# A transformer layer on one core: the output projection from f32 to 16-bit parts, its weight's parts made inside the heads, the bias moved out of the opening, and a new order behind the heads

## The chip, the cores and the metric

The kernel runs on one core of a Trainium2 chip. The metric is the device time of one launch in microseconds (us). The engines are TensorE (PE: matmuls; its weight loads are shown as PEld), VectorE (DVE), ScalarE (ACT), GpSimd (POOL) and SyncE (SP, which here only issues DMAs). They run their own instruction lists and wait for each other through semaphores.

## The reference

One layer on 2048 tokens of 128 channels, all in f32: causal attention with 16 heads of 64 and a relative bias that is clipped at a distance of 16, output projection with bias, residual and layernorm, then a gated feed-forward part (width 352) whose inputs and weights are rounded to 4-bit values in blocks of 16, residual and layernorm.

```
q, k, v = x Wq[h], x Wk[h], x Wv[h]
scores  = q k^T / 8 + rel_table[clip(j - i, -16, 16) + 16, h],  -inf where j > i
out     = concat over heads of softmax(scores) v        # 2048 x 1024
x1      = layernorm(x + out @ Wp + bp)                  # Wp 1024 x 128
h       = silu(fp4(x1) fp4(w_gate)^T) * (fp4(x1) fp4(w_up)^T)
result  = layernorm(x1 + fp4(h) fp4(w_down)^T)
```

## The kernel before

Each engine has a list of instructions that is written out in Python, in five functions at the end of the kernel. Between an opening and a part behind the heads they all call `steps`, which goes through 16 heads of 20 slots.

**Heads.** A slot covers a group of keys for a chunk of 256 queries; groups are 384, 896 or 1024 columns wide. In a slot PE makes the scores (L554, L555, f16 products of q and k in two parts), fills a piece of the next head's row maxima (L518, L523) and runs `weigh` (L576, L579, L581) for the group four slots earlier. ACT takes the exponentials (`exps`, L671), and the high f16 half of the group one slot earlier (`prob_high`, L678); POOL makes the low half two slots behind (`prob_low`, L699). DVE adds the bias band (L657, L660), reduces the maxima (L718) and normalises finished outputs (L739). `weigh` multiplies the halves with v's halves in three f16 products: high with v_hi, low with v_hi, high with v_low. It waits for `prob_low` of its group before the first of them.

One PSUM bank, `misc`, is passed round by a table per kind of head: in some slots it holds a projection of q and k for a coming head ("proj", PE L492 and L502, then ACT's qk_hi L597 and DVE's qk_lo L705), v ("v", ACT L607), turned maxima ("mt") or a turned output ("tr"). "tr" turns a pair of finished heads to channels by tokens (PE L589), and DVE's `keep_out` copies it to SBUF as f32 (L647). The next user of the bank waits for the one before. The four pieces of a pair come in slots 7, 12 and 17 of an odd head and slot 5 of the next even one. In slot 6 of each head POOL also splits the weights of the head after next (`split_w`, L690, L691, L694). Some odd heads have the rounding of the feed-forward weights on DVE beside all this.

**Output projection.** `attend(c, first, end)` adds, for the 512 tokens of chunk c, the products of head pairs first to end: an f32 matmul for each pair and each 128 tokens (L846; the profile shows two passes for each), and with the last pair four products with the identity that add x and the bias (L852). In head 15 the eight pairs of chunk 0 stand in slots 3, 4, 6, 8, 9, 11, 13 and 15, and at slot 18 DVE takes the chunk's statistics (`stats_x`, L913, L916). The bias bp is added to all of x once, on POOL, in the opening (L1275), after both bp and Wp have come in through ACT's DMA queue.

**Opening.** x and the weights come in, are scaled by units drawn from their largest values and split into f16 parts. DVE makes the units of Wq and Wk (`w_units`, L1573 to L1580) after five of head 0's maxima; POOL splits weights, fills a zeroed buffer (L1272), adds bp (L1275) and makes the low part of v (`v_rest`, L625). SP then stores v (`load_v`), reloads q and k (`shuffle`) and turns the maxima through memory (`write_max`, `spread_max`).

**Behind the heads.** The rest is four chunks of tokens in an order that is written out for each engine: `attend`, `stats_x`, `root` (ACT), `centre` (DVE), `norm_x` (ACT), `scale_x`, `clamp_x` (ACT), `round_x` and `factor_x` (POOL) make the 4-bit x, `turn_x` and `gate_up` (L893, L894) are PE's, `silu` (ACT) and `gated` (DVE) make h, `hid_scales`, `divide_hid` (POOL, L1126), `clamp_hid`, `round_hid` (L954, L957) and `scale_hid` (POOL, L1137) round it, `turn_hid` (L1045) and `project_down` (L1064, with x by L1066) finish on PE, and `stats_z`, `root`, `centre`, `norm_z` are the last layernorm. The last four groups of `weigh` of head 15 are spread among them.

## Time and profile before

| what | value |
|---|---|
| median of three runs | 836.91 us (835.81 to 837.65) |
| profiled execution | 835.33 us, its span 833.5 us |
| mean granted clock of TensorE | 0.981 of full speed |
| busy: PE, DVE, ACT, POOL | 775.3, 666.8, 676.2, 662.8 us |
| opening, up to gapless scores | about 55 us |
| heads | about 55 to 740 us, 43 to 44 us each |
| behind the heads | about 740 to 833.5 us |

The span is the time between the first and last instruction in the trace; the profiled execution took 1.8 us more. Busy times overlap, so they don't add up to the span, and what a change is worth is read from the stretch in which it lies. The clock is that which the throttle granted to TensorE, as a share of its full speed of 2.4 GHz; the lower of its two levels is half of it.

### The profile page before, as it was taken

How to read it: one execution, taken by the hardware profiler on the slowest of the kernel's cores; microseconds unless marked ns; L12 is line 12 of the kernel's file. 1: busy time of each engine (PE TensorE's matmuls, PEld its weight loads, DVE VectorE, ACT ScalarE, POOL GpSimd, SP SyncE). 2: the span in 40 equal slices, each digit the busy share in tenths (PEclk: the TensorE clock that was granted, in tenths of full speed). 3: DMA queues.
4: the chain of work that ended last, by engine and by line, in shares of the span. 5: the costliest groups of instructions: out<-in, count | busy, mean ns of one | idle time of the engine just before them, and what ended most of it. 6: DMA issues, size and time to landing. Idle time of an engine off the chain costs nothing.

```text
span 833.5 us, 27726 instructions
## 1 busy us (share of the span) xinstructions
PE 775.3 (93%) x11092; PEld 632.5 (76%) x11092; DVE 666.8 (80%) x1548; ACT 676.2 (81%) x868; POOL 662.8 (80%) x428
## 2 busy tenths in 40 slices
PE   5689999999999999999999999999999999999875
PEld 3357777878788788878887777877877778998664
DVE  5798899888987888779878988798788886248984
ACT  5578888888788888988888888888888888877674
POOL 6478888979798898888878988898879799863442
PEclk9699999999999999999999999999999999999987
DMA  7551211213131212131304040312213120000000
GB/s 215 143 135 34 77 48 50 72 41 81 40 82 40 76 47 75 46 76 36 86 8 113 8 112 9 91 30 58 64 41 81 40 79 8 3 2 2 1 26 26
DMA packets 68682, 47.99 MB, mean 58 GB/s; under 512 B 43692, under 2 KB 54028, under 8 KB 68556
## 3 DMA queue, kind: packets, MB, share of 16 engines
q1 hardware_dynamic: 67168, 45.35, 20.9%
q8 instruction: 91, 1.49, 0.8%
q10 hardware_dynamic: 1388, 0.85, 0.4%
q14 instruction: 35, 0.29, 0.1%
HBM read 11.36 MB, written 1.15 MB: 15 GB/s over the span
## 4 chain that ended last, share of the span: by engine, by line
PE 62%; DVE 19%; DMA 6%; issue 5%; POOL 3%; SPq 2%; ACT 2%; ACTq 0%; DVEq 0%; POOLq 0%
PE max_scores L518 11%; PE scoresT L554 10%; PE scoresT L555 9%; PE out_acc L576 6%; PE out_acc L581 6%; DVE max_parts L718 6%; PE out_acc L579 6%; PE misc L492 3%; PE max_scores L846 3%; DMA score_operands<-max_scratch 2%; POOL probs_parts L699 2%; PE misc L502 2%; DMA score_operands<-qk_lo 2%; DVE qk_lo L705 2%; DMA max_scratch<-max_rows 1%
## 5 line engine op out<-in xcount | busy, mean ns | idle before, releaser
L699 POOL TENSOR_TENSOR probs_parts<-probs,probs_parts 128x1024 f16<-128x1024 f32 (+1 forms) x320 | 586.2, 1855 | 91.8 <-ACT probs_parts L678 90.6
L718 DVE TENSOR_REDUCE max_parts<-max_scores 128x1 f32<-128x512 f32 (+3 forms) x578 | 371.0, 653 | 63.6 <-PE max_scores L523 29.8
L671 ACT ACTIVATE probs<-scoresT 128x1024 f32<-128x1024 f32 (+1 forms) x320 | 286.2, 894 | 90.1 <-DVE scoresT L660 50.3
L678 ACT ACTIVATE probs_parts<-probs 128x1024 f16<-128x1024 f32 (+1 forms) x320 | 295.3, 923 | 0.0
L554 PE MATMUL scoresT<-score_operands 128*128 128x256 f16 (+1 forms) x1152 | 261.7, 266 | 6.2 <-DMA score_operands<-max_scratch 6.2
L555 PE MATMUL scoresT<-score_operands 128*128 128x256 f16 (+1 forms) x1152 | 255.0, 266 | 0.0
L576 PE MATMUL out_acc<-v_head,probs_parts 128*128 128x65 f16 x2176 | 235.2, 192 | 2.6 <-POOL probs_parts L699 0.6
L579 PE MATMUL out_acc<-v_head,probs_parts 128*128 128x65 f16 x2176 | 235.5, 192 | 0.0
L581 PE MATMUL out_acc<-v_head,probs_parts 128*128 128x64 f16 x2176 | 234.9, 194 | 0.0
L518 PE MATMUL max_scores<-score_operands 128*128 128x512 f16 (+3 forms) x640 | 216.6, 351 | 19.4 <-DVE max_parts L718 15.4
L576 PEld LDWEIGHTS out_acc<-v_head,probs_parts 128*128 128x128 f16 x2176 | 205.3, 98 | 20.3 <-issue 7.9
L579 PEld LDWEIGHTS out_acc<-v_head,probs_parts 128*128 128x128 f16 x2176 | 204.6, 97 | 18.1 <-issue 0.2
L581 PEld LDWEIGHTS out_acc<-v_head,probs_parts 128*128 128x128 f16 x2176 | 204.9, 97 | 0.0
L554 PEld LDWEIGHTS scoresT<-score_operands 128*128 128x128 f16 x1152 | 112.4, 98 | 28.7 <-issue 4.6
L555 PEld LDWEIGHTS scoresT<-score_operands 128*128 128x128 f16 x1152 | 112.4, 98 | 23.8
L518 PEld LDWEIGHTS max_scores<-score_operands 128*128 128x128 f16 x640 | 62.5, 98 | 47.6 <-issue 33.5
L660 DVE TENSOR_TENSOR scoresT<-scoresT,bias_keys 128x288 f32<-128x288 f32 x128 | 58.1, 454 | 5.7 <-PE scoresT L555 5.6
L523 PE MATMUL max_scores<-bias_max,idb 128*128 128x144 bf16 (+1 forms) x256 | 53.2, 227 | 0.0
L492 PE MATMUL misc<-x_parts,w_parts 128*128 128x512 f16 x180 | 48.7, 379 | 2.2 <-DVE v_then_out L633 1.3
L739 DVE SCALAR_TENSOR_TENSOR out_pair<-out_acc,scales,rden 128x128 f32<-128x128 f32 x128 | 44.9, 351 | 4.6
L657 DVE TENSOR_TENSOR scoresT<-scoresT,bias_keys 128x16 f32<-128x16 f32 x112 | 19.6, 175 | 35.8 <-PE scoresT L555 35.5
L597 ACT ACTIVATE qk_hi<-misc,scales 128x512 f16<-128x512 f32 x61 | 41.9, 686 | 7.0 <-PE misc L492 6.7
(191 smaller groups left out, 764.2 us busy)
## 6 DMA issues: line engine op xcount, KB each, us to landing
v_head<-v_then_out SPq DMA_DIRECT2D x16, 520.0 KB, 5.1
score_operands<-qk_hi SPq DMA_DIRECT2D x32, 256.0 KB, 3.3
score_operands<-qk_lo SPq DMA_DIRECT2D x64, 128.0 KB, 3.0
score_operands<-qk_hi SPq DMA_DIRECT2D x62, 128.0 KB, 3.1
score_operands<-max_scratch SPq DMA_DIRECT2D x31, 128.0 KB, 2.8
probs<-band_scratch SPq DMA_DIRECT2D x1, 1152.0 KB, 6.0
probs_parts<-band_scratch SPq DMA_DIRECT2D x1, 1152.0 KB, 6.1
x_tokens<-in_L_attn_x_dram SPq DMA_DIRECT2D x4, 256.0 KB, 4.1
```

The source lines that it names most:

```text
L492: last = pe.matmul(misc[:, 0:512], w16[:, p, a, :], x16[:, b, cols], start=(n == 0), stop=(n == 2))
L518: last = pe.matmul(bank[:, col:col + keys], ma[p][:, t * P:t * P + P], sa[p][:, key:key + keys], start=True, stop=not (own or beside))
L554: pe.matmul(o, sa[p][:, keys], ma[p][:, q0:q0 + w], start=True, stop=False)
L555: last = pe.matmul(o, sc[p][:, keys], mb[p][:, q0:q0 + w], start=False, stop=True)
L576: pe.matmul(o, ph[b][:, col + P * n:col + P * n + P], v_hi1, start=start, stop=False, skip_group_check=True)
L579: pe.matmul(o, pl[b][:, col + P * n:col + P * n + P], v_hi1, start=False, stop=end, skip_group_check=True)
L581: last = pe.matmul(o[:, 0:D], ph[b][:, col + P * n:col + P * n + P], v_low, start=False, stop=end, skip_group_check=True)
L660: last = v.tensor_tensor(s, s, bias.to_broadcast([P, 2, BAND]), ALU.add)
L671: act.activation(pr[:, g % NR, 0:n], st[g % 2][:, 0:n], ACT.Exp, scale=exp_scale).then_inc(exp_done, 1)
L678: act.activation(ph[g % 4][:, 0:n], pr[:, g % NR, 0:n], ACT.Copy).then_inc(hi_done, 1)
L699: pool.tensor_tensor(pl[g % 4][:, 0:n], pr[:, g % NR, 0:n], ph[g % 4][:, 0:n], ALU.subtract).then_inc(lo_done, 1)
L718: v.tensor_reduce(dst, src, AX.X, ALU.max).then_inc(mx_reduced, 1)
```

## The change

Five things change.

- **Projection in 16-bit parts.** The turned output is kept as two f16 halves in the same storage: `out_high` on ACT (a copy from PSUM) and `out_low` on DVE (PSUM minus the high half) in place of `keep_out`. `attend` makes three f16 products in place of one in f32. The identity products go; DVE adds x in `stats_x` (one 128x512 operation that also scales by `un_o`), and statistics and `norm_x` read SBUF. `normalise` multiplies by 1.0, the scale of v being part of `un_o`.
- **Wp's parts.** DVE reduces Wp to its largest value at slot 18 of head 10, head 11 finds and spreads the unit with two more uses of bank misc (slots 5 and 14), ACT makes the high half at slot 6 of head 14 and DVE the low half at slot 2 of head 15, in the storage of Wv's parts.
- **Opening.** DVE's block of units goes behind the first turned maxima. POOL's addition of bp leaves the opening and comes back in four pieces in slot 3 of heads 2 to 5. The DMAs of bp and Wp go from ACT's queue to SP's, in front of `load_v`.
- **weigh** takes its products in the order high v_hi, high v_low, low v_hi; its wait stays in front.
- **Behind the heads** the order on PE, ACT, DVE and POOL is new.

```diff
+BIAS_AT = [(2, 3), (3, 3), (4, 3), (5, 3)]
+WP_USES = {1: ("proj", 1, 3), 2: ("mt", 0, 1), 5: ("top", 0, 0), 7: ("tr", 0, 0), 9: ("proj", 2, 0), 11: ("mt", 1, 0), 12: ("tr", 0, 1), 14: ("spread", 0, 0),
+          15: ("proj", 2, 1), 17: ("tr", 0, 2), 19: ("proj", 2, 2)}
...
-        def keep_out(v, i, h, c):
-            v.wait_ge(tr_ready, i * NC4 + ((h - 1) // 2 * NC4 + c + 1))
-            v.tensor_copy(ot(i + (h - 1) // 2)[:, 512 * c:512 * c + 512], misc[:, 0:512]).then_inc(tr_done, 1)
+        def out_high(act, i, h, c):
...
+            act.wait_ge(tr_ready, NC4 * pair + c + 1)
+            act.activation(ot(pair, 0)[:, 512 * c:512 * c + 512], misc[:, 0:512], ACT.Copy).then_inc(out_hi, 1)
+        def out_low(v, i, h, c):
...
+            v.wait_ge(out_hi, NC4 * pair + c + 1)
+            v.scalar_tensor_tensor(ot(pair, 1)[:, 512 * c:512 * c + 512], misc[:, 0:512], 1.0,
+                                   ot(pair, 0)[:, 512 * c:512 * c + 512], ALU.mult, ALU.subtract).then_inc(tr_done, 1)
...
+        def scale_of_wp(v, i, h, n):
...
+            link(v, v.tensor_scalar(top_o, spread_top(3), 1e-30, None, ALU.max))
+            link(v, v.reciprocal(s_o, top_o))
+            link(v, v.tensor_scalar(s_o, s_o, 2.0 ** 15, None, ALU.mult))
+            v.scalar_tensor_tensor(un_o, top_o, 2.0 ** -15, un_v, ALU.mult, ALU.mult).then_inc(wp_units, 1)
...
+        def split_wp_high(act):
...
+            act.activation(wp_part(0), wp_flat, ACT.Copy, scale=s_o).then_inc(wp_high, 1)
...
+        def split_wp_low(v):
...
+            v.scalar_tensor_tensor(wp_part(1), wp_flat, s_o, wp_part(0), ALU.mult, ALU.subtract).then_inc(wp_low, 1)
...
         def attend(pe, c, first, end):
-                    pe.matmul(bank[:, P * t:P * t + P], ot(k)[:, a:a + P], wp_sb[:, k, :], start=(k == t == 0), stop=False,
-                              skip_group_check=True)
+                    for n, (o, w) in enumerate(((0, 0), (0, 1), (1, 0))):
+                        last = pe.matmul(bank[:, P * t:P * t + P], ot(k, o)[:, a:a + P], wv16[:, w, C * k:C * k + C],
+                                         start=(k == t == n == 0), stop=(k == H // 2 - 1 and n == 2), skip_group_check=True)
             if end == H // 2:
-                if c == 0:
-                    pe.wait_ge(xbp_ready, 1)
-                for t in range(4):
-                    last = pe.matmul(bank[:, P * t:P * t + P], id32[:], xb[:, 4 * c + t, :], start=False, stop=True,
-                                     skip_group_check=True)
                 last.then_inc(att_ready, 1)
...
         def stats_x(v, c):
-            stats(v, c, attend_bank(c), att_ready, 0)
+            v.wait_ge(att_ready, c + 1)
+            if c == 0:
+                v.wait_ge(xbp_ready, NC4)
+            v.scalar_tensor_tensor(tokens(c), attend_bank(c), un_o, tokens(c), ALU.mult, ALU.add).then_inc(x2_rd, 1)
+            v.wait_ge(x2_rd, c + 1)
+            stats(v, tokens(c), 0)
...
+        def add_bias(pool, n):
...
+            four = xb[:, 4 * n:4 * n + 4, :]
+            pool.tensor_tensor(four, four, bp_sb[:].rearrange("p (o c) -> p o c", o=1).to_broadcast([P, 4, C]),
+                               ALU.add).then_inc(xbp_ready, 1)
...
             spread_max(sp, 0, 0)
+            sp.dma_start(bp_sb[:], bp.rearrange("(o c) -> o c", o=1).to_broadcast([P, C])).then_inc(small_in, 16)
+            sp.dma_start(wp_sb[:], wp.rearrange("(q p) c -> p q c", p=P)).then_inc(small_in, 16)
             load_v(sp, 0, 0)
...
             pool.memset(wraw, 0.0).then_inc(w_place, 1)
-            pool.wait_ge(xt_ready, NC4)
-            pool.wait_ge(small_in, 32)
-            pool.tensor_tensor(xb[:], xb[:], bp_sb[:].rearrange("p (o c) -> p o c", o=1).to_broadcast([P, NT, C]),
-                               ALU.add).then_inc(xbp_ready, 1)
             for c in range(NC4):
                 v_rest(pool, 0, 0, c)
...
             attend(pe, 2, 3, 6)
+            attend(pe, 2, 6, 8)
             turn_x(pe, 0)
...
-            turn_hid(pe, 3, 2)
-            turn_hid(pe, 3, 3, hid_kept=14)
             project_down(pe, 3, 0)
+            turn_hid(pe, 3, 2)
             project_down(pe, 3, 1)
+            turn_hid(pe, 3, 3, hid_kept=14)
...
             stats_z(v, 2)
+            centre(v, 6, 4)
             round_hid(v, 3, 1)
-            centre(v, 6, 4)
```

The order on POOL in the opening, before: the last operation of the first split_w, the zeroed buffer, the addition of bp (x_tokens), four pieces of v_rest, and head 0's first prob_low.

```order
L694 TENSOR_TENSOR w_parts<-w_scaled,w_parts 128x128
L1272 MEMSET x_channels 128x1120
L1275 TENSOR_TENSOR x_tokens<-x_tokens,bp 128x2048
L625 TENSOR_TENSOR v_then_out<-out_pair,v_then_out 128x8x64 x4
L699 TENSOR_TENSOR probs_parts<-probs,probs_parts 128x384
L699 TENSOR_TENSOR probs_parts<-probs,probs_parts 128x896
```

And now, from the same place:

```order
L712 TENSOR_TENSOR w_parts<-w_scaled,w_parts 128x128
L1347 MEMSET x_channels 128x1120
L636 TENSOR_TENSOR v_then_out<-out_pair,v_then_out 128x8x64 x4
L717 TENSOR_TENSOR probs_parts<-probs,probs_parts 128x384
L717 TENSOR_TENSOR probs_parts<-probs,probs_parts 128x896
L717 TENSOR_TENSOR probs_parts<-probs,probs_parts 128x1024
```

The addition of bp, 128x2048, is gone from in front of v_rest.

POOL in head 4, before: prob_low of slots 0 to 4, then split_w, then prob_low(5).

```order
L699 TENSOR_TENSOR probs_parts<-probs,probs_parts 128x384
L699 TENSOR_TENSOR probs_parts<-probs,probs_parts 128x896
L699 TENSOR_TENSOR probs_parts<-probs,probs_parts 128x1024
L699 TENSOR_TENSOR probs_parts<-probs,probs_parts 128x384
L699 TENSOR_TENSOR probs_parts<-probs,probs_parts 128x1024
L690 TENSOR_TENSOR w_scaled<-wqk,w_units 128x128
L691 TENSOR_TENSOR w_parts<-wqk,w_units 128x128
L694 TENSOR_TENSOR w_parts<-w_scaled,w_parts 128x128
L699 TENSOR_TENSOR probs_parts<-probs,probs_parts 128x896
```

And now (L717 is prob_low, L1132 a piece of the bias):

```order
L717 TENSOR_TENSOR probs_parts<-probs,probs_parts 128x384
L717 TENSOR_TENSOR probs_parts<-probs,probs_parts 128x896
L1132 TENSOR_TENSOR x_tokens<-x_tokens,bp 128x512
L717 TENSOR_TENSOR probs_parts<-probs,probs_parts 128x1024
L717 TENSOR_TENSOR probs_parts<-probs,probs_parts 128x384
L717 TENSOR_TENSOR probs_parts<-probs,probs_parts 128x1024
L708 TENSOR_TENSOR w_scaled<-wqk,w_units 128x128
L709 TENSOR_TENSOR w_parts<-wqk,w_units 128x128
L712 TENSOR_TENSOR w_parts<-w_scaled,w_parts 128x128
L717 TENSOR_TENSOR probs_parts<-probs,probs_parts 128x896
```

A 128x512 addition stands behind the second prob_low, in front of those that weigh waits for.

DVE in the opening, before: five maxima of head 0 (L718), the block of units, five more maxima, their combination.

```order
L718 TENSOR_REDUCE max_parts<-max_scores 128x1 x5
L1573 RECIPROCAL scales<-scales 128x3
L1574 TENSOR_SCALAR scales<-scales 128x3
L1576 TENSOR_SCALAR w_units<-pick,scales 128x64
L1578 SCALAR_TENSOR_TENSOR scales<-scales 64x1
L1576 TENSOR_SCALAR w_units<-pick,scales 128x64
L1578 SCALAR_TENSOR_TENSOR scales<-scales 64x1
L1580 TENSOR_TENSOR scales<-scales 128x1
L718 TENSOR_REDUCE max_parts<-max_scores 128x1 x3
L718 TENSOR_REDUCE max_parts<-max_scores 128x2 x2
L724 TENSOR_REDUCE max_tiles<-max_parts 128x8
```

And now:

```order
L736 TENSOR_REDUCE max_parts<-max_scores 128x1 x8
L736 TENSOR_REDUCE max_parts<-max_scores 128x2 x2
L742 TENSOR_REDUCE max_tiles<-max_parts 128x8
L746 TENSOR_SCALAR max,mx_top<-max_tiles 128x8
L736 TENSOR_REDUCE max_parts<-max_scores 128x1
L654 CAST max_rows<-misc 8x128
L1646 SCALAR_TENSOR_TENSOR scales<-scales 128x1
L1648 SCALAR_TENSOR_TENSOR scales<-scales 128x1
L736 TENSOR_REDUCE max_parts<-max_scores 128x1
L1651 RECIPROCAL scales<-scales 128x3
L1652 TENSOR_SCALAR scales<-scales 128x3
L1654 TENSOR_SCALAR w_units<-pick,scales 128x64
```

The block of units, which began at L1573 and is now L1651 to L1658, follows the turned maxima (max_rows) and the two scales behind them.

## Rows read from the trace of the kernel before

**Rows 1.** Share of busy time on the page: engine, busy us, share of the span, instructions.

```profile
PE 775.3 (93%) x11092; PEld 632.5 (76%) x11092; DVE 666.8 (80%) x1548; ACT 676.2 (81%) x868; POOL 662.8 (80%) x428
```

**Rows 2.** The span in stretches: length, busy time (count) of each engine, clock, DMA share, GB/s.

```profile
75.00:700.00 625.00, 604.02 (x9378) 494.50 (x9376) 526.39 (x1204) 534.67 (x660) 542.62 (x328) 1.00 0.22 58
...
740.00:760.00 20.00, 20.00 (x219) 19.08 (x218) 13.53 (x36) 12.17 (x22) 5.96 (x5) 1.00 0.01 2
...
780.00:800.00 20.00, 16.09 (x89) 13.27 (x87) 19.23 (x43) 14.93 (x29) 9.90 (x10) 0.83 0.05 14
800.00:833.50 33.50, 20.10 (x116) 16.87 (x116) 19.09 (x50) 19.50 (x37) 8.72 (x8) 0.83 0.08 24
```

**Rows 3.** The chain of waits, opening: start, us, engine and line.

```profile
38.26 0.32 ACT v_then_out L607
...
40.42 4.36 POOL v_then_out L625 x4
...
52.53 2.45 DMA score_operands<-max_scratch
...
55.11 0.27 PE scoresT L554
```

**Rows 4.** Timeline of POOL, opening: start, us, operation, [idle before, what ended it].

```profile
35.93 4.52 POOL L1275 TENSOR_TENSOR x_tokens<-x_tokens,bp 128x2048 f32<-128x2048 f32 x1 [4.39 <-DMA wp<-in_L_attn_Wp_dram]
```

**Rows 5.** Timeline of DVE, opening.

```profile
27.47 0.17 DVE L1573 RECIPROCAL scales<-scales 128x3 f32<-128x3 f32 x1
...
39.50 0.47 DVE L660 TENSOR_TENSOR scoresT<-scoresT,bias_keys 128x288 f32<-128x288 f32 x1 [1.70 <-PE scoresT L555]
...
44.55 0.75 DVE L705 SCALAR_TENSOR_TENSOR qk_lo<-misc,scales,qk_hi 128x512 f16<-128x512 f32 x1
```

**Rows 6.** Timeline of POOL, head 4.

```profile
234.85 2.13 POOL L699 TENSOR_TENSOR probs_parts<-probs,probs_parts 128x1024 f16<-128x1024 f32 x1 [0.43 <-ACT probs_parts L678]
...
238.34 9.04 POOL L699 TENSOR_TENSOR probs_parts<-probs,probs_parts 128x896 f16<-128x896 f32 x5
```

**Rows 7.** Timeline of PE, heads 4 and 5: the first product of weigh(5).

```profile
240.29 0.20 PE L576 MATMUL out_acc<-v_head,probs_parts 128*128 128x65 f16 x1
...
284.12 0.20 PE L576 MATMUL out_acc<-v_head,probs_parts 128*128 128x65 f16 x1 [0.45 <-POOL probs_parts L699]
```

**Rows 8.** Timeline of ACT, head 4.

```profile
237.51 0.60 ACT L607 ACTIVATE v_then_out<-misc 128x512 f16<-128x512 f32 x1
```

**Rows 9.** Timeline of DVE, behind the heads.

```profile
754.34 0.69 DVE L954 SCALAR_TENSOR_TENSOR bias_keys<-bias_keys 128x512 f32<-128x512 f32 x1 [1.46 <-ACT bias_keys L974]
...
771.58 1.76 DVE L957 SCALAR_TENSOR_TENSOR bias_keys<-bias_keys 128x512 f32<-128x512 f32 x1
```

**Rows 10.** Timeline of POOL, behind the heads.

```profile
771.03 1.77 POOL L1137 TENSOR_TENSOR score_operands<-score_operands,x_channels 128x704 f32<-128x704 f32 x1 [1.64 <-DVE score_operands L957]
```

**Rows 11.** The chain of waits, head 15 and behind it.

```profile
730.24 0.97 PE max_scores L846 x8
731.21 0.89 PE max_scores L852 x8
738.48 7.23 PE max_scores L846 x64
```

**Rows 12.** The chain of waits, opening: a group of 16-bit products.

```profile
58.94 0.67 PE misc L502 x12
```

**Rows 13.** Timeline of DVE, end of the heads.

```profile
742.32 0.18 DVE L933 RECIPROCAL rstd<-variance_eps 128x4 f32<-128x4 f32 x1 [3.08 <-ACT variance_eps L929]
...
750.09 0.69 DVE L1137 TENSOR_TENSOR bias_keys<-bias_keys,x_qscale 128x512 f32<-128x512 f32 x1
```

**Rows 14.** Timeline of PE, near the end.

```profile
792.58 0.90 PE L1045 MATMUL misc<-id,score_operands 128*128 128x128 f32 x3 [2.94 <-POOL score_operands L1137]
...
801.09 0.83 PE L1064 MATMUL out_acc<-w_down_t,score_operands 128*128 128x128 f32 x6
...
821.36 1.49 PE L1064 MATMUL out_acc<-w_down_t,score_operands 128*128 128x128 f32 x6
```

258 lines of the change are left out of this document (147 added, 111 removed).

## The prediction

> **What bounds the kernel now.** I read first the busy shares of the page, then the stretches, the chain of waits at both ends, and last the engines' own timelines where an instruction comes or goes. TensorE is busy for 775.3 us, 93% of the span, and POOL for 80% [rows 1]. The stretches say where that holds: between 75 and 700 us PE is busy 604.0 of 625.0 us at full clock, between 740 and 760 all the time; from 800 on it is busy 20.1 of 33.5 us, at clock 0.83, and the end is waits between engines [rows 2]. So a cut of PE work counts up to 760, a cut of waiting counts before 55 us and after 760, and in the heads an extra instruction on another engine counts only where PE comes to wait for it.
>
> The opening's chain runs through POOL: from ACT's last part of v at 38.26 it comes to v_rest (L625, four of them, 40.42 to 44.78), then to the fetch of the maxima (2.45 us) and the scores, which run without a gap from 55.11 on [rows 3]. In front of v_rest POOL adds the bias to all of x, 4.52 us from 35.93 [rows 4].
>
> **Opening.** Removed from that chain: the 4.52 us on POOL. v_rest can start when ACT's parts are there, 38.6 instead of 40.42, so the chain would gain 1.8 here and nearly all of its later stops with it. But another wait is nearly as late: DVE's second qk_lo of head 1 starts at 44.55 and ends at 45.30, and SP's shuffles wait for it too [rows 5]. It comes forward by the other edit: seven tiny operations of 0.17 and a little more, from 27.47 until the maxima go on at 29.1, move behind the first maxima: 1.5 us. DVE's idle 1.70 before 39.50 can shrink as well, because the scores it waits for follow from the same maxima [rows 5]. The two loads moved to SP (bias and Wp) are two more issues there, in time in which SP waits for v_rest anyway. The units now come some 6 us later for POOL's split of head 1's weights; if head 1's projections wait for that, little is left. Bounds: 0.5 so, and 3.2 if the whole idle 1.70 goes too. I take the gate's 1.5 and a third of the idle time. **Opening: -2.1 (-3.2 to -0.5).**
>
> **Bias on POOL in heads 2 to 5.** The sum comes back as four pieces behind prob_low(1) of heads 2 to 5, each 4.52/4 = 1.13 us. POOL has 82 of 625 us idle [rows 2], but the place matters. In head 4 POOL idles 0.43 before the 1024-wide prob_low(4) at 234.85, makes split_w, and from 238.34 the 896-wide prob_low(5); 9.04 us for the five in that row leave about 1.89 for this one, so it ends at 240.23, and PE's weigh(5) starts at 240.29 [rows 6, 7]: slack 0.06. In head 5 PE already waits 0.45 for POOL at 284.12 [rows 7]. So 1.13 - 0.43 = 0.70 of each piece arrives at PE; less a slack like that, 0.6 in each of four heads, together 2.5. What would absorb it: a late PE also delays the next exps, and POOL's idle time later in the head takes the delay back; then the cost is near nothing.
>
> **The output's halves in the heads.** 32 copies to f32 on DVE become 32 on ACT (f16 from PSUM, as L607's 0.60 [rows 8]) and 32 subtractions on DVE at the price of a qk_lo, 0.75 [rows 5], against 0.69 for a DVE operation of this width: 32 x 0.06 = 2 us of DVE work in all, which now waits for ACT. Behind ACT's copy stands prob_high, and POOL waits for that. In the even heads' slot 5 it is the very prob_high that releases the row at 234.85, so up to 0.6 goes to weigh(5) where the bias hasn't made POOL later already: head 6, 0.4 by the same sum. Elsewhere I cost it at nothing: even heads carry four L607 copies in the same kind of place already.
>
> **Wp's parts.** Added: a 128x1024 reduce and a 128x1024 subtraction on DVE, a 128x1024 copy on ACT, two small matmul groups on PE in head 11, and there a chain of four tiny DVE operations (0.17 each, as 27.47 [rows 5]) for which the next user of bank misc waits one slot later. The wide ones lie in engines' idle time; what can surface is the bank's turnover, 0.3 on PE and 0.7 of chain. I take 1.0 (0 to 3), and 0.5 for the subtraction at head 15's slot 2, for which the first projection waits.
>
> DVE's operations can be held by POOL: 771.58 took 1.76 where an operation of the same width took 0.69 at 754.34, and POOL's L1137 ran from 771.03 to 772.80 [rows 9, 10]. The Trainium skill, "SBUF — State Buffer", section "Who interferes with whom", says that of two such operations the one that starts first keeps the other out if the DVE operation has two SBUF sources, and not if one source is PSUM. The trace agrees. By that rule out_low and the added x (one source in PSUM) are never held, and the tiny operations of head 11 may each be held by a prob_low of up to 2.13 us; it would add up to some 4 us in head 11 and none elsewhere.
>
> **Heads: 2.5 + 0.4 + 1.0 + 0.5 = +4.4 (+0.5 to +7).** The new order of the three products in weigh moves nothing: each still loads its own weights, and the wait stays in front of all.
>
> **Head 15.** Eight pieces of projection stand in slots where PE is always busy: each 0.97 for eight passes [rows 11]. Twelve 16-bit products took 0.67 in L502 [rows 12]. 8 x 0.30 = 2.4, and the identity products of x, 0.89 [rows 11], go: 3.3 of PE work less. Not all of it reaches the head's end: DVE now adds x (0.75, PSUM and SBUF, the form of qk_lo), and a half more, in front of the last bands, for which the last exps wait. I take about half, **-1.5 (-3.3 to 0)**.
>
> **Behind the heads.** PE: chunk 1 has 7.23 for its 64 passes and 0.89 of identity [rows 11]; 96 products at 0.67/12 take 5.4, 2.8 less, and so for chunks 2 and 3: 8.3. DVE: three more adds of 0.75, 2.2. Which of them the end follows is told by DVE's timeline: it is idle 6.5 of the 20 us from 740 to 760, in waits like 3.08 and 1.46 (742.32, 754.34), and only 0.8 of the 20 from 780 to 800 [rows 2, 9, 13]. So from 754 on DVE is the bound and gets more to do; what PE gives back can only pull DVE forward, by a part of the 6.5. From the new order I see two things at the very end: project_down(3,0) moves ahead of two transposes, so a group of 1.49 at the low clock (821.36; at full clock 0.83, 801.09 [rows 14]) leaves the last piece of the chain; and centre(6) moves ahead of round_hid(3,1), where DVE will wait for ACT's root, some 1.4. These two are even. I take 2.7 of the 6.5 as recovered: +2.2 - 2.7 = **-0.5 (-4 to +3)**.
>
> **The sum.** -2.1 + 4.4 - 1.5 - 0.5 = +0.3. The profiled run took 835.33 (833.5 in the span, 1.8 around it), so 835.6 for it; the median of the runs is 836.91, 1.6 above the profiled one, so **837.2** for a median.
>
> **The rivals.**
> A, the cover holds: the bias pieces are absorbed (heads 4.4 - 2.5 = +1.9), head 15 gives all 3.3, and behind the heads 4.2 of the 6.5 come back (-2.0): -2.1 + 1.9 - 3.3 - 2.0 = -5.5, 831.4. For it: POOL's 82 idle us, and the even heads' L607. Against: the 0.06 of slack at 240.29.
> B, slower by POOL: weigh(5) waits on POOL in heads 2 to 6 and drags the later slots with it, the tiny operations of head 11 are held (1.5 more), the projections wait for the later units, and of DVE's idle time behind the heads only 1.1 comes back: -0.5 + 5.9 - 1.5 + 1.1 = +5.0, 841.9. It decides once PE shows a wait on POOL at that place in at least four heads. For it: the 0.45 already seen at 284.12. Against: the opening's gate, which only needs DVE.
> C, the clock: before 792.58 PE waited 2.94, and in the stretch from 780 to 800 its granted clock was 0.83 [rows 2, 14]: part of it at the lower level, 1.2 GHz. In the new order attend(2) ends at about 738.5 + 10.7 = 749.2, and turn_x(0) waits for DVE's chunk 0, before complete at 750.8 [rows 13] and now behind an add: 2 to 3 us of waiting. If the clock falls there, the next 3.2 us of PE work (an estimate for the turn, two weighs, one gate_up) take 6.4: +3.2 on the forecast, 840.4. The Trainium skill, "TensorE: Matmul & The Clock Gate", section "Loop structure matters more than you think", says that long waits between matmuls cool the engine; the rows at 792.58 agree. Against: from 754 on DVE is the bound and covers part of it.
>
> **Chances.** Gain and loss cancel, +0.3 (own range 834 to 840): 0.45. A 0.30, B 0.15, C 0.10. The likeliest gives 837.2; A below and B above set the range, 830.5 to 842. A measurement of this kernel can tell about 0.2%, 1.7 us, from no change. A is faster, B and C are slower; of the forecast's 0.45 I give 0.10 to faster, 0.27 to the same and 0.08 to slower. Together: faster 0.40, same 0.27, slower 0.33.
>
> **What would show it.** Scores without a gap from about 53.0 instead of 55.11; waits on POOL at weigh(5) in heads 2 to 5, and these heads longer by about 0.6 each; DVE idle for less than 6.5 us in the 20 us behind the heads, and hardly at all after; PE below full clock behind turn_x(0) only in C. The forecast is wrong if heads 2 to 5 are as long as before, or if the stretch behind the heads shrinks by over 4 us.

## The result, and the profile after

| | before | after |
|---|---|---|
| median | 836.58 us (835.81 to 837.65, 4 runs) | 827.57 us (826.36 to 828.28, 4 runs) |
| ratio | | 0.9895 (95%: 0.9872 to 0.9918) |
| profiled execution, its span | 835.33, 833.5 us | 826.36, 824.6 us |

The change made the kernel 9.0 us faster; forecast was 837.2 us, no change, and the result lies 2.9 us below the range. The first reading is where the 9.0 us of span went. The first exponential of each head (ACT) cuts the span into pieces that both kernels have:

| stretch | before | after | difference | forecast |
|---|---|---|---|---|
| start to head 1 | 91.98 | 89.70 | -2.28 | -2.1 |
| heads 1 to 14 | 608.78 | 604.79 | -3.99 | +4.4 |
| head 15, to the end of its last exponential | 38.97 | 37.22 | -1.75 | -1.5 |
| behind it | 93.79 | 92.85 | -0.94 | -0.5 |

The border between the first two rows, before and after:

```profile
91.98 0.49 ACT L671 ACTIVATE probs<-scoresT 128x384 f32<-128x384 f32 x1 [0.24 <-DVE scoresT L660]
```

```profile
89.70 0.49 ACT L689 ACTIVATE probs<-scoresT 128x384 f32<-128x384 f32 x1 [0.24 <-DVE scoresT L678]
```

Three of four terms have about the size of the forecast (of the forecast's 4.4, 0.5 was for an operation in head 15 and belongs in the third row); the heads' term has the wrong sign. The first row holds 0.2 us that is not the change's: the first qk_lo of the kernel starts at 16.99 before and at 16.82 after, and anywhere from 15.8 to 17.0 in the profiles below. The last row is smaller than what the same code takes more or less from one execution to the next (in the part on the prediction). Busy times of the page, after (engine, us, share, instructions; [rows 1]):

```profile
PE 762.8 (93%) x11192; PEld 618.7 (75%) x11192; DVE 655.6 (80%) x1559; ACT 691.0 (84%) x899; POOL 661.8 (80%) x431
```

The stretches after, in the columns of [rows 2], with borders moved by the 8 us by which the heads end earlier:

```profile
75.00:692.00 617.00, 598.33 (x9319) 489.58 (x9318) 512.81 (x1200) 545.92 (x685) 543.47 (x330) 1.00 0.23 59
...
732.00:752.00 20.00, 15.93 (x258) 14.65 (x255) 13.49 (x39) 11.97 (x24) 5.28 (x4) 0.91 0.01 2
...
772.00:792.00 20.00, 15.28 (x77) 11.02 (x76) 18.38 (x39) 16.07 (x31) 9.92 (x10) 0.91 0.00 1
792.00:824.60 32.60, 19.57 (x135) 17.25 (x133) 17.55 (x49) 18.42 (x37) 9.28 (x9) 0.91 0.11 33
```

In the heads PE does the same work in less time. Right behind them PE is no longer busy all the time (15.9 of 20 us, before 20.0), at clock 0.91: the 16-bit products are done, and PE waits.

**Opening.** POOL after; the split of head 1's weights now waits 8.34 us for the units, v_rest (L636) follows it without the bias [rows 4]:

```profile
34.79 0.45 POOL L708 TENSOR_TENSOR w_scaled<-wqk,w_units 128x128 f32<-128x128 f32 x1 [8.34 <-DVEq L1659]
...
37.16 4.35 POOL L636 TENSOR_TENSOR v_then_out<-out_pair,v_then_out 128x512 f16<-128x512 f32 x4
```

DVE after: the block of units, the first bias band, head 1's second qk_lo [rows 5]:

```profile
33.13 0.17 DVE L1651 RECIPROCAL scales<-scales 128x3 f32<-128x3 f32 x1
...
38.01 0.47 DVE L678 TENSOR_TENSOR scoresT<-scoresT,bias_keys 128x288 f32<-128x288 f32 x1 [0.38 <-PE scoresT L566]
...
43.07 0.75 DVE L723 SCALAR_TENSOR_TENSOR qk_lo<-misc,scales,qk_hi 128x512 f16<-128x512 f32 x1
```

And the chain of waits, where scores run without a gap (start, us, engine and line; [rows 3]):

```profile
53.07 0.11 PE scoresT L565
```

qk_lo starts at 43.07 instead of 44.55, DVE's wait in front of its first band is 0.38 instead of 1.70, and the scores come at 53.07, against 55.11 before and 53.0 forecast.

**Heads 2 to 5.** POOL in head 4, after ([rows 6]; L1132 is a piece of the bias), and PE's weigh(5) ([rows 7]):

```profile
226.80 1.27 POOL L1132 TENSOR_TENSOR x_tokens<-x_tokens,bp 128x512 f32<-128x512 f32 x1
228.03 5.10 POOL L717 TENSOR_TENSOR probs_parts<-probs,probs_parts 128x1024 f16<-128x1024 f32 x3
...
234.49 9.04 POOL L717 TENSOR_TENSOR probs_parts<-probs,probs_parts 128x896 f16<-128x896 f32 x5
```

```profile
236.44 0.20 PE L587 MATMUL out_acc<-v_head,probs_parts 128*128 128x65 f16 x1 [0.24 <-POOL probs_parts L717]
```

The piece takes 1.27, prob_low(4) no longer waits for ACT but is itself the last, and PE waits 0.24 for POOL where it started without a wait. Head 4 is 44.21 us instead of 43.54: +0.67. This has the sign and the size of the delay that the prediction worked out; the runs below say which part of it is the piece's.

**Where the heads gained.** By heads: 1, 3, 13 and 14 are shorter by 2.06, 0.91, 1.21 and 0.47 (together 4.65); 2, 4, 5 and 6 longer by 0.66, 0.67, 0.36 and 0.18 (1.87); 12 shorter by 1.51; 7 to 11 longer by 0.31 in all. Heads 1, 3, 13 and 14 have steps of the feed-forward weights' rounding on DVE, instructions that the change does not touch (7, 9 and 11 have some too, which take as long after as before: 1.95 and 1.94 for the first of head 9). In head 1 before, DVE's timeline behind slot 12 (the copy of the output, a step of the rounding, maxima; columns as in [rows 4]):

```profile
118.57 0.68 DVE L647 COPY v_then_out<-misc 128x512 f32<-128x512 f32 x1
119.17 1.43 DVE L1116 TENSOR_SCALAR x_channels<-x_channels 128x48 f32<-128x48 f32 x1
120.52 1.27 DVE L718 TENSOR_REDUCE max_parts<-max_scores 128x1 f32<-128x512 f32 x2
```

POOL's and PE's timelines at the same time, before:

```profile
116.58 3.98 POOL L699 TENSOR_TENSOR probs_parts<-probs,probs_parts 128x1024 f16<-128x1024 f32 x2 [0.47 <-ACT probs_parts L678]
```

```profile
121.34 0.38 PE L518 MATMUL max_scores<-score_operands 128*128 128x512 f16 x1 [0.56 <-DVE max_parts L718]
```

The step L1116 works on 128x48 values and takes 1.43 us: POOL's second prob_low of this row is running, since 118.67, and both end together at 120.6. The maxima behind it are late, and PE waits for them. After, DVE, POOL and ACT at the same place:

```profile
116.13 0.68 DVE L664 SCALAR_TENSOR_TENSOR v_then_out<-misc,v_then_out 128x512 f16<-128x512 f32 x1
116.72 0.18 DVE L1189 TENSOR_SCALAR x_channels<-x_channels 128x48 f32<-128x48 f32 x1
116.81 1.41 DVE L736 TENSOR_REDUCE max_parts<-max_scores 128x1 f32<-128x512 f32 x2
```

```profile
114.19 2.13 POOL L717 TENSOR_TENSOR probs_parts<-probs,probs_parts 128x1024 f16<-128x1024 f32 x1 [0.47 <-ACT probs_parts L696]
116.78 6.11 POOL L717 TENSOR_TENSOR probs_parts<-probs,probs_parts 128x896 f16<-128x896 f32 x3 [0.45 <-ACT probs_parts L696]
```

```profile
115.26 0.60 ACT L659 ACTIVATE v_then_out<-misc 128x512 f16<-128x512 f32 x1
115.76 0.94 ACT L696 ACTIVATE probs_parts<-probs 128x896 f16<-128x896 f32 x1
```

The same step (L1189) takes 0.18. ACT's new copy out_high (L659) stands in front of prob_high, so the next prob_low starts at 116.78, and DVE's step, at 116.72, is 0.06 us in front of it. Summed over its twenty operations in DVE's timeline, the rounding takes 26.6 us in the heads before and 18.9 after. "SBUF — State Buffer", section "Who interferes with whom", in the Trainium skill says that tensor_scalar and the forms with two SBUF sources can shut out POOL, or be shut out, and that the order of issue decides which; the trace agrees, with 1.43 against 0.18 for the same instruction.

A second difference that the prediction missed: the mean of normalise. Groups by line, DVE, before, then after (with out_low, L664):

```profile
L739 DVE SCALAR_TENSOR_TENSOR out_pair<-out_acc,scales,rden 128x128 f32<-128x128 f32 x128 | 44.9, 351 | 4.6
```

```profile
L757 DVE SCALAR_TENSOR_TENSOR out_pair<-out_acc,rden 128x128 f32<-128x128 f32 x128 | 37.3, 292 | 4.4
...
L664 DVE SCALAR_TENSOR_TENSOR v_then_out<-misc,v_then_out 128x512 f16<-128x512 f32 x32 | 21.9, 684 | 9.7 <-ACT v_then_out L659 9.7
```

The multiplier in the instruction (1.0) in place of one read from SBUF (un_v) saves 59 ns each time, 7.6 us of DVE's work in 128 (with the 1.0 read from SBUF, in the first run below, it is 351 ns again); and out_low, which also has a number for its multiplier, takes 684 ns, as much as the copy it replaces, not the 0.75 of a qk_lo, whose scale comes from SBUF.

### The profile page after: what moved, and what is told of

It is laid out like the page before. It is cut to its first block, busy times and chain, and to the rows that moved or that the text cites. A ratio compares the mean times of both kernels' runs of the same rounds, so it can differ in the third digit from the quotient of the medians.

```text
span 824.6 us, 27975 instructions
## 1 busy us (share of the span) xinstructions
PE 762.8 (93%) x11192; PEld 618.7 (75%) x11192; DVE 655.6 (80%) x1559; ACT 691.0 (84%) x899; POOL 661.8 (80%) x431
## 3 DMA queue, kind: packets, MB, share of 16 engines
q8 instruction: 92, 1.51, 0.8%
## 4 chain that ended last, share of the span: by engine, by line
PE 57%; DVE 18%; POOL 10%; issue 6%; DMA 4%; ACT 4%; SPq 1%; ACTq 0%; DVEq 0%; POOLq 0%
PE max_scores L529 10%; PE scoresT L565 9%; PE scoresT L566 9%; POOL probs_parts L717 8%; DVE max_parts L736 5%; PE out_acc L587 5%; PE out_acc L590 5%; PE out_acc L592 5%; PE misc L503 4%; DVE qk_lo L723 2%; PE misc L513 2%; DMA score_operands<-qk_lo 2%; PE misc L600 1%; DMA score_operands<-max_scratch 1%; DVE scoresT L678 1%
## 5 line engine op out<-in xcount | busy, mean ns | idle before, releaser
L717 POOL TENSOR_TENSOR probs_parts<-probs,probs_parts 128x1024 f16<-128x1024 f32 (+1 forms) x320 | 587.1, 1860 | 81.2 <-ACT probs_parts L696 80.0
L587 PE MATMUL out_acc<-v_head,probs_parts 128*128 128x65 f16 x2176 | 233.3, 193 | 3.4 <-POOL probs_parts L717 1.9
L592 PE MATMUL out_acc<-v_head,probs_parts 128*128 128x65 f16 x2176 | 232.6, 192 | 0.0
L587 PEld LDWEIGHTS out_acc<-v_head,probs_parts 128*128 128x128 f16 x2176 | 203.2, 96 | 23.5 <-issue 8.5
L590 PEld LDWEIGHTS out_acc<-v_head,probs_parts 128*128 128x128 f16 x2176 | 202.3, 97 | 17.7 <-issue 0.2
L592 PEld LDWEIGHTS out_acc<-v_head,probs_parts 128*128 128x128 f16 x2176 | 203.2, 99 | 0.0
L723 DVE SCALAR_TENSOR_TENSOR qk_lo<-misc,scales,qk_hi 128x512 f16<-128x512 f32 x61 | 45.5, 745 | 0.0
```

The lines of the kernel that those rows point to most:

```text
L587: pe.matmul(o, ph[b][:, col + P * n:col + P * n + P], v_hi1, start=start, stop=False, skip_group_check=True)
L590: pe.matmul(o[:, 0:D], ph[b][:, col + P * n:col + P * n + P], v_low, start=False, stop=False, skip_group_check=True)
L592: last = pe.matmul(o, pl[b][:, col + P * n:col + P * n + P], v_hi1, start=False, stop=end, skip_group_check=True)
L717: pool.tensor_tensor(pl[g % 4][:, 0:n], pr[:, g % NR, 0:n], ph[g % 4][:, 0:n], ALU.subtract).then_inc(lo_done, 1)
```

## The experiments

Theory H: POOL's shift freed the rounding's operations in heads 1, 3, 13 and 14. Rival N: DVE simply has less to do, by normalise. Head lengths below are from one profile of each run.

**Normalise with its multiplier in SBUF.**

```diff
+        one = k8[:, 25:26]
...
-            v.scalar_tensor_tensor(on[:, 2 * c:2 * c + 2, D * (h % 2):D * (h % 2) + D], o[:, :, 0:D], 1.0,
+            v.scalar_tensor_tensor(on[:, 2 * c:2 * c + 2, D * (h % 2):D * (h % 2) + D], o[:, :, 0:D], one,
...
+            link(v, v.memset(one, 1.0))
```

> The changed kernel, but normalise multiplies by a 1.0 that it reads from SBUF for each partition, as the kernel before did with un_v, in place of the number 1.0 in the instruction. Theory H (the heads' gain comes from POOL being shifted, so that DVE's operations of the weights' rounding in heads 1, 3, 13 and 14 are no longer held by prob_low): normalise goes from 0.29 back to 0.35, heads 1, 3, 13 stay within 0.3 us of the changed kernel's 42.2, 42.5, 42.6, and the whole loses under 2 us. Rival N (the gain comes from normalise's 128 x 0.06 = 7.5 us less DVE work): heads 1 to 14 lose most of the 4.0 us by which they are shorter, each some 0.3, and the whole is 3 to 4 us slower than the changed kernel, about 831.

828.81 us (828.43 to 831.85), ratio to before 0.9915 (0.9892 to 0.9938). Heads 1, 3 and 13 are 42.27, 42.52 and 42.60; heads 1 to 14 lose 0.6 us. N is out as the cause of the heads' gain. The step in head 1 starts at 116.81, in the same hundredth as POOL (by the trace's times 8 ns behind it), and still takes 0.18: the margin is gone, and at this distance the trace can't say which came first. The profiled span was 3.1 us longer, 2.5 of it behind the heads (below).

**An added ACT copy in the kernel before.**

```diff
+                if use and use[0] == "tr" and h < H - 1:
...
+                    half = wp_sb[:].rearrange("p k c -> p (k c)")[:, 0:512]
+                    eng.activation(half, half, ACT.Copy)
                 if old(HI_LAG):
                     prob_high(eng, i, *lagged(u, HI_LAG))
```

> The kernel before, with one more ACT copy (128x512, Wp onto itself, some 0.5 to 0.6 us, needed by nobody) in front of prob_high in the 28 slots of heads 1 to 14 in which a turned output passes: work added, nothing taken away. Theory H: POOL's prob_low behind it comes later, DVE's operation of slot 12 in heads 1, 3 and 13 runs in the gap (0.2 to 0.5 instead of 1.4 to 1.8), these heads get shorter by 1 to 2 us each and the whole is 1.5 to 4 us faster than before, about 833 to 835. Rival N, and any theory in which added work only costs: the same or up to 2 us slower than before; the operations stay at 1.4 to 1.8.

840.79 us (838.43 to 842.75), ratio 1.0053 (1.0036 to 1.0070): slower, against H as I had put it. DVE and POOL in head 1:

```profile
118.80 1.85 DVE L1120 TENSOR_SCALAR x_channels<-x_channels 128x48 f32<-128x48 f32 x1
```

```profile
118.71 3.99 POOL L699 TENSOR_TENSOR probs_parts<-probs,probs_parts 128x896 f16<-128x896 f32 x2 [0.37 <-ACT probs_parts L678]
```

The copy (0.62) did shift POOL, by 0.4 counted from the start of the head, but that is too little: prob_low starts at 118.71, the step at 118.80, 0.09 behind it, and now it is held for the whole prob_low, 1.85 instead of 1.43. Head 1 is 45.22. This made H exact: not the gap counts, but which of the two starts first.

**The same with a longer copy, in odd heads alone.**

```diff
+                if use and use[0] == "tr" and h % 2 and h < H - 1:
...
+                    whole = wp_sb[:].rearrange("p k c -> p (k c)")
+                    eng.activation(whole, whole, ACT.Copy)
```

> The kernel before, with an ACT copy (128x1024, Wp onto itself, about 1.05 us, needed by nobody) in front of prob_high in the three slots of odd heads 1 to 13 in which a turned output passes. Theory H, made exact: whether DVE's operation of the weights' rounding is held is decided by which of it and the next prob_low starts first; with the copy of 0.62 DVE came 0.09 us after POOL, in the changed kernel it comes 0.06 before. A copy longer by 0.4 puts POOL 0.3 behind DVE: the operations behind slots 12 and 17 of heads 1, 3 and 13 take 0.2 to 1.0 instead of 1.4 to 2.1, these heads are 1 to 2 us shorter than before (44.3, 43.4, 43.8), and the whole is 1 to 4 us faster than before although only work was added. Rival (added ACT work only costs, as in the run with the shorter copy): 3 to 6 us slower than before.

831.93 us (829.31 to 836.20), ratio 0.9952 (0.9935 to 0.9969): the kernel before gets 4.0 us faster by work that nobody needs.

```profile
119.08 0.18 DVE L1120 TENSOR_SCALAR x_channels<-x_channels 128x48 f32<-128x48 f32 x1
```

```profile
119.42 1.89 POOL L699 TENSOR_TENSOR probs_parts<-probs,probs_parts 128x896 f16<-128x896 f32 x1 [0.79 <-ACT probs_parts L678]
```

The step starts 0.34 in front of POOL and takes 0.18. Heads 1, 3 and 13 are 42.38, 42.20 and 42.71 (before 44.28, 43.44, 43.77), and heads 1 to 14 take 604.6 us: what the whole change reached there, 604.8.

**Two tiny DVE operations in the changed kernel.**

```diff
-        k8 = sb("scales", [P, 25])
+        k8 = sb("scales", [P, 26])
...
+            if engine == "dve" and (h, s) in ((1, 12), (1, 17), (3, 12), (3, 17), (13, 12), (14, 9)):
+                for n in range(2):
+                    link(eng, eng.memset(k8[:, 25:26], 0.0))
             if engine == "dve" and (h, s) in QUANT_AT:
```

> The changed kernel with two tiny DVE operations (a memset of one value for each partition, some 0.1 us each with their wait, needed by nobody) in front of the weights' rounding in six places: slots 12 and 17 of heads 1 and 3, slot 12 of head 13, slot 9 of head 14. Theory H: DVE comes 0.1 to 0.2 us behind prob_low's start instead of 0.06 in front of it, the rounding's operations are held again for up to 1.9 us, heads 1, 3 and 13 get longer by 1 to 2 us each, and the whole is 3 to 6 us slower than the changed kernel, for 1.5 us of DVE work in all. Rival (what counts is the amount of DVE work): under 1 us slower, heads 1, 3 and 13 within 0.4 us of the changed kernel.

837.24 us (834.57 to 838.75), ratio 1.0008 (0.9996 to 1.0019): twelve operations of 59 ns, 0.7 us of DVE work, cost the whole gain.

```profile
117.14 1.72 DVE L1192 TENSOR_SCALAR x_channels<-x_channels 128x48 f32<-128x48 f32 x1
```

```profile
116.93 3.98 POOL L717 TENSOR_TENSOR probs_parts<-probs,probs_parts 128x896 f16<-128x896 f32 x2 [0.46 <-ACT probs_parts L696]
```

The step starts 0.21 behind POOL and takes 1.72; heads 1, 3 and 13 are 45.62, 45.58 and 44.27, heads 1 to 14 are 8.7 us longer. That is 9.7 us over the changed kernel, where I had expected 3 to 6: held from the start of a prob_low, a step loses more than it did before the change, when it came 0.5 or 0.8 us into it. The rival, that only the amount of DVE work counts, is out. H holds in both directions.

**The bias pieces one slot earlier.**

```diff
-BIAS_AT = [(2, 3), (3, 3), (4, 3), (5, 3)]
+BIAS_AT = [(2, 2), (3, 2), (4, 2), (5, 2)]
```

> The changed kernel with the four pieces of the bias one slot earlier in heads 2 to 5: behind prob_low(0) instead of behind prob_low(1), where the trace shows POOL waiting 1.6 us for ACT at each head's start. Theory: a piece of 1.13 fits there, PE's waits on POOL at weigh(5) in heads 2, 3 and 4 (0.24, 0.75, 0.54) go, and the whole is 1.0 to 2.0 us faster than the changed kernel, 825.5 to 826.5. Rival (the delay is absorbed later in each head): the waits go, heads 2 to 5 are as long as before, and the time is the same.

826.33 us (823.66 to 827.76), ratio 0.9884 (0.9860 to 0.9907). Heads 2 to 5 are 43.86, 41.75, 43.86 and 41.68: 2.3 us less than in the changed kernel (44.22, 42.53, 44.21, 42.53). The whole times alone don't separate the two (the intervals overlap); the heads do. The rival, that the delay is taken back, is out: POOL's pieces cost 2.3, near the 2.5 of the prediction, though not 0.6 in each head but 0.4 in the even and 0.8 in the odd ones. Not all of PE's waits on POOL go, as I had expected: head 3's does, but 0.34 and 0.21 stay in heads 2 and 4, as 0.35 does in head 6, which never had a piece, and heads 2 and 4 are still 0.3 longer than before.

**The bias back in the opening.**

```diff
-BIAS_AT = [(2, 3), (3, 3), (4, 3), (5, 3)]
+BIAS_AT = []
...
             pool.memset(wraw, 0.0).then_inc(w_place, 1)
...
+            pool.tensor_tensor(xb[:], xb[:], bp_sb[:].rearrange("p (o c) -> p o c", o=1).to_broadcast([P, NT, C]),
+                               ALU.add).then_inc(xbp_ready, NC4)
...
+            act.dma_start(bp_sb[:], bp.rearrange("(o c) -> o c", o=1).to_broadcast([P, C])).then_inc(small_in, 16)
+            act.dma_start(wp_sb[:], wp.rearrange("(q p) c -> p q c", p=P)).then_inc(small_in, 16)
```

> The changed kernel with the bias added in the opening as before, one 128x2048 operation on POOL in front of v_rest, its two loads on ACT's queue again, and no pieces in heads 2 to 5; the units stay behind the maxima. Theory (two gates of the opening, v_rest and DVE's second qk_lo, and the pieces cost 1.5 in heads 2 to 5): the opening gives back 1.5 to 2.3 of its 2.3 us, heads 2 to 5 gain 1.5, the whole within 1 us of the changed kernel. Rival (qk_lo alone was the gate): the opening stays as in the changed kernel, and the whole is 1.5 us faster.

831.63 us (830.94 to 832.21), ratio 0.9944 (0.9923 to 0.9964). Head 1 starts at 93.80: 4.1 us later than in the changed kernel and 1.8 later than before; heads 2 to 5 gain 2.0. Both were expected smaller. The input also came early in this profile: the first qk_lo starts at 15.83, against 16.82 in the changed kernel and 16.99 before. Counted from there, head 1 starts 5.1 us later than in the changed kernel and 3.0 later than before. With the units late POOL's split starts at 33.80 instead of 29.13, the bias follows it at 36.17, and v_rest ends at 45.00, counted in the same way 1.4 later than before; how that becomes 3.0 at head 1 was not followed. The rival, that qk_lo alone was the gate, is out.

**The units back in front.**

```diff
-            for n in range(FIRST_ENDS[0]):
+            for n in range(FIRST_ENDS[0] // 2):
                 max_reduce(v, 0, 0, n)
+            link(v, v.reciprocal(units[:, 1:4], tops[:, 1:4]))
...
```

> The changed kernel with DVE's block of seven units back among the first maxima, in front of the turned maxima; the bias stays out of the opening. Theory (the two edits share one gate): the maxima and the scores of slot 0 come 1.4 us later, DVE's second qk_lo with them, and head 1 starts at about 91.1 instead of 89.7; the whole is 1.0 to 1.5 us slower than the changed kernel. Rival (the bias alone made the opening's gain): head 1 starts at 89.7 as in the changed kernel.

828.79 us (827.88 to 832.21), ratio 0.9910 (0.9893 to 0.9926). Head 1 starts at 90.52, 0.8 us later (1.4 expected). From the first qk_lo it takes 73.48, against 72.88 in the changed kernel (72.78 to 72.92 in all seven profiles with its opening) and 74.99 before: with the bias gone and the units still in front the opening gains 1.5 of its 2.1, and the units behind the maxima bring another 0.6. The profiled span, 830.4, is long for another reason, below.

**weigh's old order.**

```diff
-                    pe.matmul(o[:, 0:D], ph[b][:, col + P * n:col + P * n + P], v_low, start=False, stop=False,
...
-                    last = pe.matmul(o, pl[b][:, col + P * n:col + P * n + P], v_hi1, start=False, stop=end,
+                    pe.matmul(o, pl[b][:, col + P * n:col + P * n + P], v_hi1, start=False, stop=end,
...
+                    last = pe.matmul(o[:, 0:D], ph[b][:, col + P * n:col + P * n + P], v_low, start=False, stop=end,
```

> The changed kernel with weigh's three products in the old order (high v_hi, low v_hi, high v_low). Theory: each product loads its own weights, so the order is worth nothing: PE's weight loads stay the same in number, heads 1 to 14 within 0.5 us of the changed kernel's 604.8. Rival (two products in a row with the same high half save a load or a wait): heads 1 to 14 longer by 1 us or more.

828.99 us (828.52 to 830.20), ratio 0.9908 (0.9881 to 0.9936). Heads 1 to 14 take 606.3, 1.5 us more: 0.46 in head 1 and 0.05 to 0.11 in eleven of the others. The whole times don't separate the two kernels, the heads do: between the three profiles whose heads are the same (the changed kernel, the units in front, the old order behind the heads) those eleven differ by 0.03 at most. So the new order is worth up to 1.5 us, not nothing; why, no run here shows.

**The old order behind the heads.**

```diff
             attend(pe, 2, 3, 6)
-            attend(pe, 2, 6, 8)
             turn_x(pe, 0)
...
             silu(act, 0, 3)
+            out_high(act, 0, H - 1, 3)
...
```

> The changed kernel with the order of the kernel before on PE, ACT, DVE and POOL behind the heads (out_low in keep_out's place, out_high behind silu of chunk 0's last part). Theory: the 16-bit parts bring little there, since DVE is the bound and has three more additions; the stretch from the last exps to the end is 93 to 96 us with either order, and the whole within 2 us of the changed kernel. Rival (the new order is what turns PE's 8 us less into time): 3 to 6 us slower than the changed kernel.

829.15 us (828.58 to 831.33), ratio 0.9923 (0.9907 to 0.9940), between the two: 1.6 us over the changed kernel, with intervals that overlap. The profile has 96.8 us behind the heads. The time does not settle it, since the same code there takes 92.9 to 97.9 us from one execution to the next; what the run does show of DVE's work and of PE's wait stands in the part on the prediction.

**The rounding moved behind out_low, with the bias pieces in slot 2.**

```diff
-BIAS_AT = [(2, 3), (3, 3), (4, 3), (5, 3)]
+BIAS_AT = [(2, 2), (3, 2), (4, 2), (5, 2)]
...
-            (7, 9): 10, (7, 16): 11, (9, 9): 12, (9, 16): 13, (11, 9): 14, (11, 16): 15, (13, 9): 16, (13, 12): 17, (13, 16): 18,
+            (7, 12): 10, (7, 17): 11, (9, 12): 12, (9, 17): 13, (11, 12): 14, (11, 17): 15, (13, 7): 16, (13, 12): 17, (13, 17): 18,
```

> The changed kernel with two moves: the bias pieces in slot 2 (as in the earlier run), and the steps of the weights' rounding in heads 7, 9, 11 and 13, which stood in slots 9, 12 and 16, in slots 7, 12 and 17, directly behind out_low, where DVE starts just in front of the next prob_low. Theory H: the steps in slots 12 and 17 are not held any more (0.5 to 1.0 instead of 1.0 to 2.0), PE's waits on DVE's maxima in heads 9, 11 and 13 (1.4, 1.5, 0.7) fall to 0.3 to 0.5, heads 7 to 13 get 2 to 3 us shorter in all; with the 2.3 us of the bias pieces the whole is 822 to 825. Rival (POOL is held instead and PE waits for prob_low): the steps are short, but heads 7 to 13 are as long as in the changed kernel, and the whole is that of the run with the bias pieces moved alone, about 826.

824.05 us (821.55 to 827.04), ratio 0.9844 (0.9819 to 0.9869): the lowest median here, 12.4 us under the kernel before, though its interval overlaps that of the run with the bias pieces moved alone. The two large steps of head 9, which took 1.94 and 1.79 in the changed kernel (DVE):

```profile
459.70 0.95 DVE L1207 TENSOR_TENSOR x_channels<-x_channels,bias_keys 128x768 f32<-128x768 f32 x1
...
470.37 0.95 DVE L1207 TENSOR_TENSOR x_channels<-x_channels,bias_keys 128x768 f32<-128x768 f32 x1
```

And POOL's prob_low beside the first of them, then the first step in the changed kernel:

```profile
459.79 9.75 POOL L717 TENSOR_TENSOR probs_parts<-probs,probs_parts 128x896 f16<-128x896 f32 x5 [0.49 <-ACT probs_parts L696]
```

```profile
455.89 1.94 DVE L1207 TENSOR_TENSOR x_channels<-x_channels,bias_keys 128x768 f32<-128x768 f32 x1
```

Now POOL is held: the first operation of that row takes 2.60, where one of this width takes 1.89 elsewhere. That is the rival's mechanism, but it costs less than it frees. Heads 7 to 13 take 303.1 us, with the bias pieces moved alone 305.4: 2.3 less, as H expected. (Heads 1 to 14 together are only 1.1 less, since head 5, where the two kernels are the same, took 1.1 more, with 1.46 instead of 0.42 of waiting for DMA.) Head 13 is the exception (42.89 against 42.53): its step in slot 7 still takes 1.48.

## Why the prediction was wrong

**The step that failed** is the heads' sum, "2.5 + 0.4 + 1.0 + 0.5 = +4.4" (measured in heads 1 to 14: -4.0), and in it the sentence on the output's halves, "Elsewhere I cost it at nothing". It priced the instructions that the change adds by what waits for them, and never asked what an instruction that stays does when POOL's row is shifted by half a microsecond. The rule on who is held was in the prediction, but applied only to the new operations. And it was read as a rule for two SBUF sources, while the held step L1116 has one. Twenty old operations of the rounding stood beside POOL's, several of them held by 1.2 us each, and visibly so in the trace of before. The run with the long copy shows that this alone gives 4.2 us in heads 1 to 14, the run with the tiny operations that it can be lost again.

**The terms beside it.** The bias pieces were right in sum: 2.5 forecast, 2.0 and 2.3 measured in two runs. The even heads' out_high was put at 0.4 in head 6 alone; there it cost 0.2, and another 0.3 in each of heads 2 and 4, which the pieces do not hide. Head 11 is 0.3 longer (1.0 forecast for Wp's units; no run takes them out). The 0.5 for the subtraction lies in head 15 and was added to the wrong stretch. weigh's order was put at nothing and brings up to 1.5. normalise's multiplier was missed: 7.6 us of DVE work, of which 0.6 shows in the heads. That out_low and the added x are never held came true: the 32 and 4 of them take 0.68 to 0.69 and 0.74 each. Head 12 is 1.5 shorter; before, PE waits 1.68 there for the fetch of the maxima, and the three runs of the kernel before or with ACT copies all have 45.4 to 45.7 for it, all nine with the change 43.9 to 44.6. What makes that fetch late was not tried and stays open. With 4.2 for the freed rounding these add up to about -4.4, and the heads gave -4.0; the rest is less than what head 10 alone varies by (44.5 to 45.3 us in executions of the same code, with longer or shorter waits on fetches).

**Opening.** The sum was right (-2.1; measured -2.3, or -2.1 counted from the first qk_lo), but its parts were not. I gave 1.5 to the units and the rest to DVE's idle time; the bias's leaving was only to let these through. With only the bias gone the opening gains 1.5, with the units moved as well 0.6 more; with only the units moved it loses 3.0. That the sum came out is partly luck.

**Head 15.** -1.5 forecast, -1.75 measured; with the 0.5 above, -1.0 forecast. That half of the 3.3 would arrive was a guess, and no run takes it apart.

**Behind the heads.** -0.5 forecast and -0.94 measured is luck. The profiles with the code of before there took 93.8, 95.5 and 94.8 us, the eight with the changed code 92.9 to 97.9: no gain is shown. Nor was the mechanism as put. PE's busy time falls by 8.8 us (75.3 to 66.5; 8.3 forecast). But DVE was to have 2.2 us more work and to get back 2.7 of 6.5 idle us in the first 20. It is busy 13.49 of those 20 after, 13.53 before [rows 2]: nothing came back. And its work fell. The stretch behind the heads before, and with the change but the old order (columns of [rows 2]):

```profile
739.73:833.50 93.77, 75.33 (x559) 64.70 (x557) 70.41 (x160) 60.78 (x112) 34.58 (x30) 0.90 0.04 12
```

```profile
730.30:827.10 96.80, 69.44 (x605) 56.96 (x602) 73.00 (x163) 61.96 (x113) 34.52 (x30) 0.90 0.04 12
```

In the old order DVE has 73.0 us, 2.6 more than before, so the added operations cost about what the prediction said. In the new order the same operations take 68.3 (below). What got shorter are operations like those that POOL held at 771.58 [rows 9, 10]. The 704-wide step of the rounding, with the old order and with the new one:

```profile
L1012 DVE SCALAR_TENSOR_TENSOR score_operands<-score_operands 128x704 f32<-128x704 f32 x8 | 9.3, 1157 | 0.3
```

```profile
L1012 DVE SCALAR_TENSOR_TENSOR score_operands<-score_operands 128x704 f32<-128x704 f32 x8 | 7.1, 892 | 0.3
```

With the old order two of the eight take 1.95, each begun 0.7 us into an operation of POOL; with the new one all take 0.89. So the order brings DVE 4.7 us, most of it in the way in which the heads gained. No run shows that any of it reaches the end.

Rival C's wait came true as well. PE after, turn_x(0) and turn_x(2) (L920), and the first with the change but the old order:

```profile
744.45 1.11 PE L920 MATMUL misc<-id,bias_keys 128*128 128x128 f32 x4 [4.07 <-DVE bias_keys L1210]
...
768.10 1.11 PE L920 MATMUL max_scores<-id,bias_keys 128*128 128x128 f32 x4 [3.87 <-DVE bias_keys L1210]
```

```profile
742.25 0.66 PE L920 MATMUL misc<-id,bias_keys 128*128 128x128 f32 x4 [4.62 <-DVE bias_keys L1210]
```

PE waits 4.07 and 3.87 for DVE, and the four products take 1.11 together, at a granted clock of 0.50; before, PE had no such wait at turn_x(0) [rows 2]. The old order has the wait too (4.62), so it does not hang on the new one. After, PE then works at the lower level until 747.4, for 2.9 us; in the run with the units in front, behind the same wait (4.08), from 745.3 until 751.3, for 6.0. The whole stretch in these two (columns of [rows 2]):

```profile
731.70:824.60 92.90, 66.52 (x605) 54.94 (x602) 68.32 (x163) 59.58 (x111) 32.21 (x30) 0.91 0.04 12
```

```profile
732.50:830.40 97.90, 70.78 (x606) 58.22 (x603) 69.72 (x163) 59.47 (x111) 32.19 (x30) 0.86 0.04 12
```

At clock 0.91 the stretch takes 92.9 us, at 0.86 97.9; the run with the tiny operations lies between (0.88, 95.0). Counted from the last exponential, DVE's operations come at the same times in both, within 0.02 us, for 18 us; the next, behind the lower level at turn_x(0), are 1.47 apart, and the rest of the 5.0 comes behind later waits. What C costs against a kernel without the wait, for which I had put 3.2, no run separates.

**The rivals.** A named the right sign by reasons that the runs refute: POOL's pieces are not absorbed, head 15 gave half, and behind the heads no gain is shown. B was right in its mechanism (after, PE waits on POOL in weigh in heads 2, 3, 4 and 6, by 0.24 to 0.75 a head) and wrong in that nothing would run against it. Its sign, a wait at that place in at least four heads, came true, and the kernel was faster all the same.

## What to carry to other kernels

When two engines share something exclusively, look in the trace of before for instructions that take several times as long as others of their form, and list which operation of the other engine each stands behind: a change that shifts either engine by tenths of a microsecond frees or holds all of them, and that can outweigh its own work. A null test is cheap: add useless work on the engine in front, and see whether the kernel gets faster. Order operations so that those that can be held come in a wait of the other engine, not by a margin of hundredths.
